# Ten small alternating loads in place of five for each input tile of a dynamic convolution

## The chip, the cores and the metric

The kernel runs on one core of one Trainium2 chip. The metric is device time in microseconds (us) of the whole program, median of the runs. The time before is 4310.91 us (3 runs, 4304.75 to 4322.37).

## The reference

A 3x3 convolution whose kernel is mixed per sample by an attention over four kernels, then batch normalisation over all samples, and ReLU. x is 8 x 32 x 512 x 512 in float32 (268 MB).

```python
pooled = x.mean(axis=(2, 3))
att = jax.nn.softmax(pooled @ w_att.T + b_att, axis=1)
k_comb = jnp.einsum('bk,koiuv->boiuv', att, kernels)
out = conv(x[b], k_comb[b]) for each sample b     # 3x3, padding SAME
mean, var = out.mean(axis=(0, 2, 3)), out.var(axis=(0, 2, 3))
out = relu((out - mean) * gamma * rsqrt(var + 1e-5) + beta)
```

## The kernel before

The work has three stages: the channels of sample 0 are averaged, then the convolution runs over 8 samples of 32 tiles of 16 image rows, and last the raw result is read back, normalised and written. A tile of x holds 32 channels on each of four groups of partitions; the group g has every fourth row of the image, four or five rows of 2 KB per partition. Two buffers of x alternate. ScalarE rounds a tile to `head`, VectorE subtracts it to get `rest`, both make a shifted copy on the other half of the partitions, and TensorE takes three products of four taps for each of four banks, 48 matmuls a tile. The loads of tile n wait for `rest_ready` of tile n-2 (the buffer is then free); in the same queue (SyncE) behind them goes one 1 MB channel of the next sample, which ScalarE averages. The 1 MB of raw result of each tile leaves by ScalarE's queue. The last sample has no channel loads.

Of the kernel before, what the change touches and what calls it, by code (L numbers as in the profile page):

```python
# [15 lines left out]
def dynamic_conv_batchnorm_relu(  # L16
# [25 lines left out]

    B, CI, H, W = x.shape
    K, CO, _, KS, _ = kernels.shape
    assert (CI, CO, KS) == (32, 32, 3) and K * CO == P
    TAPS = KS + 1
    X = W // 2
    WIN = 8
    TILES = H // (2 * WIN)
    LOADED = WIN // 2 + 1  # L50
    PAIRS = 2
    G = P // CI
# [14 lines left out]
    with ExitStack() as ctx:  # L67
        def sb(name, shape, dt=F32):
            return ctx.enter_context(nc.sbuf_tensor(name, shape, dt))

        def sem(name):
            return ctx.enter_context(nc.semaphore(name))
# [13 lines left out]
        x_tile = sb("x_tile", [P, 2, LOADED, W])  # L86
# [25 lines left out]
        zeros = sb("zeros", [CI, W])  # L112
# [29 lines left out]
        x_loaded = [sem(f"x_loaded{i}") for i in range(2)]  # L142
# [65 lines left out]
        def fixed(v):  # L208
            return isinstance(v, int)
# [13 lines left out]
        def _(sp):  # L223
# [13 lines left out]
            def load_x(b, t, slot):  # L237


                top, bottom = fixed(t) and t == 0, fixed(t) and t == TILES - 1  # L240
                for g in range(G):
                    cuts = [(0, LOADED if g < 2 else LOADED - 1)]
                    if bottom and g == 1:
                        cuts = [(0, LOADED - 1), (LOADED - 1, LOADED)]
                    if not bottom and g == 0:
                        cuts = [(0, 1), (1, LOADED)]
                    for v0, v1 in cuts:
                        dst = x_tile[g * CI:(g + 1) * CI, slot, v0:v1, :]
                        if (top and g == 0 and v0 == 0) or (bottom and g == 1 and v0 == LOADED - 1):
                            src = zeros[:, :].unsqueeze(1)  # L250
                        else:

                            at = 2 * WIN * t + 4 * v0 - (4 if g == 0 else 0)
                            src = x[bass.ds(b, 1), :, bass.ds(at, 4 * (v1 - v0)), :]
                            src = src.rearrange("b c (v o) x -> (b c) v o x", o=4)[:, :, (g - 1) % 4, :]
                        sp.dma_start(dst, src).then_inc(x_loaded[slot], 16)  # L256


            with sp.Fori(1, CI // 4) as u:
# [4 lines left out]
            def tile(b, t, slot, channels):  # L264

                n = TILES * b + t
                if fixed(n) and n == 0:
                    sp.wait_ge(zeros_set, 2)
                if not fixed(n) or n >= 2:
                    sp.wait_ge(rest_ready, n - 1)  # L270
                load_x(b, t, slot)
                if fixed(b) and b == B - 1:
                    return
                for c, s in channels:
                    sp.wait_ge(pool_summed, CI * (b + 1) + c - 1)
                    load_channel(b + 1, c, 2 + s, pool_loaded[s])
# [52 lines left out]
            for i in range(2):  # L329
# [3 lines left out]
                b = (i + 1) * B // 2 - 1  # L333
# [29 lines left out]
        def split_view(t, slot):  # L363

            return t[:, slot, 0:WIN + 1:2, :].rearrange("p w (f c) -> p w f c", f=2)[:, :, :, 0:X]

        def x_view(slot):
            return x_tile[:, slot, :, :].rearrange("p w (c f) -> p w f c", f=2)
# [10 lines left out]
        def _(act):  # L379
# [14 lines left out]

            def split_head(b, t, slot):

                act.wait_ge(x_loaded[slot], 40 * (TILES * b + t - slot) + 80)
                nc.scalar.activation(split_view(head, slot), x_view(slot), ACT.Copy).then_inc(head_ready, 1)  # L398

            def split_w_head(b):  # L400

                act.wait_ge(w_sum_chain, W_SUM_STEPS * (b + 1))
                if not fixed(b) or b > 0:
                    act.wait_ge(w_head_used, b)
                nc.scalar.activation(w_head[:, :, :].rearrange("p s m -> p (s m)"), w_sum[:, :],
                                     ACT.Copy).then_inc(w_head_ready, 1)
# [27 lines left out]
            exponentials(0)  # L434
            act.wait_ge(zeros_set, 2)
            split_head(0, 0, 0)
            split_w_head(0)
            copy_head(0, 0)

            def step(b, t, slot, i):  # L440
                n = TILES * b + t
                other = 1 - slot
                if not (fixed(t) and t == 0):
                    copy_pair(n - 1, 1, other)
                    write_raw(b, t - 1, other, i)
                last = fixed(n) and n == B * TILES - 1
                if not last:

                    if fixed(t) and t == TILES - 1:
                        split_head(b + 1, 0, other)  # L450
                    else:
                        split_head(b, t + 1, other)
                    copy_head(n + 1, other)
                pool_next(b, t, slot)
                if not fixed(n) or n >= 2:

                    act.wait_ge(raw_written[slot], 8 * (n - slot))
                    act.wait_ge(stats_done, PAIRS * n - 2)
                copy_pair(n, 0, slot)
                if fixed(t) and t == TILES - 1:  # L460
                    if not (fixed(b) and b == B - 1):
                        split_w_head(b + 1)
                    copy_pair(n, 1, slot)
                    write_raw(b, t, slot, i)
# [319 lines left out]
```

## Time and profile before

| what | value |
|---|---|
| time, median of 3 | 4310.91 us |
| the profiled execution: its own time / its span | 4318.97 / 4316.9 us |
| PE busy | 2890.5 us (67%) |
| ACT busy | 2714.8 us (63%) |
| DVE busy | 2384.7 us (55%) |
| DMA queue q1 (SyncE's), share of 16 engines | 80.5% |
| DMA queue q10 (ScalarE's) | 15.2% |
| mean granted TensorE clock | 0.837 |

PE is TensorE, DVE VectorE, ACT ScalarE. The convolution ends at about 3005 us; until then PE is busy in nearly every slice, and the DMA engines are too. Behind it no matmul runs, and DMA alone is full.

### The profile page before, as it was taken

Reading aid. Unit: us, or ns where it says so; the run is one execution under the profiler, and the core shown is the slowest. Engines: PE = TensorE matmul, PEld = TensorE weight load, DVE = VectorE, ACT = ScalarE, POOL = GpSimd, SP = SyncE. Lnnn points to the kernel's source line nnn. Section 1 sums busy time; section 2 is a strip of 40 time slices with the busy share of each in tenths; the row PEclk is TensorE's granted clock in tenths of the full one; section 3 lists DMA queues with packets and bytes.
Section 4 is the critical chain, followed back from the end, with each engine's and each line's share of the span. In section 5 each row is a group of like instructions: output and inputs, shape, how many; then the busy total and the mean of one; then the engine's idle time right before and its main releaser. Section 6 shows DMA issues by size and latency. Waiting matters only on the chain.

```text
span 4316.9 us, 41784 instructions
## 1 busy us (share of the span) xinstructions
PE 2890.5 (67%) x12320; PEld 2312.6 (54%) x12320; DVE 2384.7 (55%) x2226; ACT 2714.8 (63%) x1826; POOL 4.5 (0%) x14
## 2 busy tenths in 40 slices
PE   0999999999999999999999999998000000000000
PEld 0888788787778877887777888886000000000000
DVE  2778878877887888887778888877000000000000
ACT  7777677777777777777777776554444444344445
POOL 0000000000000000000000000000000000000000
PEclk5999999999999999999999999999555555555555
DMA  9999999999999999999999997668999999999999
GB/s 366 295 292 293 266 294 290 284 299 290 269 312 294 291 271 299 296 277 288 284 268 301 293 296 224 196 198 291 403 404 398 399 403 406 404 403 408 406 409 392
DMA packets 332520, 1376.40 MB, mean 319 GB/s; under 512 B 37328, under 2 KB 37584, under 8 KB 250576
## 3 DMA queue, kind: packets, MB, share of 16 engines
q1 hardware_dynamic: 295632, 1107.68, 80.5%
q10 hardware_dynamic: 36864, 268.45, 15.2%
q8 instruction: 9, 0.15, 0.0%
q14 instruction: 15, 0.12, 0.0%
HBM read 838.06 MB, written 536.87 MB: 319 GB/s over the span
## 4 chain that ended last, share of the span: by engine, by line
PE 41%; DMA 36%; ACT 7%; SPq 5%; issue 5%; DVE 5%; ACTq 0%; DVEq 0%
PE ps L743 41%; DMA out_dram<-arena 20%; DMA x_tile<-in_x_dram 15%; ACT arena L497 4%; DVE rest L585 3%; ACT head L398 3%; SPq L256 2%; SPq L297 2%; DMA arena<-in_x_dram 2%; SPq L304 1%; DVE stats L604 0%; DVE rest L599 0%; DVE sample_mv L618 0%; DVE w_sum L569 0%; DVE rest L595 0%
## 5 line engine op out<-in xcount | busy, mean ns | idle before, releaser
L743 PE MATMUL ps<-head,w_head 128*128 128x512 f32 x4096 | 1124.3, 396 | 18.7 <-DVE head L592 18.5
L743 PE MATMUL ps<-rest,w_head 128*128 128x512 f32 x4096 | 1124.7, 396 | 8.4 <-DVE rest L599 7.5
L743 PE MATMUL ps<-head,w_rest 128*128 128x512 f32 x4096 | 1121.4, 395 | 0.6 <-DVE w_rest L578 0.5
L585 DVE TENSOR_TENSOR rest<-x_tile,head 128x2560 fp32r<-128x2560 f32 x256 | 723.4, 2826 | 496.6 <-ACT head L398 495.8
L743 PEld LDWEIGHTS ps<-head,w_head 128*128 128x128 f32 x4096 | 769.5, 189 | 210.3 <-issue 28.4
L743 PEld LDWEIGHTS ps<-rest,w_head 128*128 128x128 f32 x4096 | 766.0, 188 | 207.5 <-DVE rest L599 27.8
L743 PEld LDWEIGHTS ps<-head,w_rest 128*128 128x128 f32 x4096 | 770.9, 188 | 186.1 <-DVE w_rest L578 2.0
L398 ACT ACTIVATE head<-x_tile 128x2560 fp32r<-128x2560 f32 x256 | 644.8, 2519 | 341.2 <-DMA x_tile<-in_x_dram 249.3
L418 ACT ACTIVATE arena<-ps 128x1024 f32<-128x1024 f32 x512 | 515.2, 1016 | 422.5 <-PE ps L743 420.5
L604 DVE BATCH_NORM_STATS2 stats<-arena 128x512 f32 (+1 forms) x1024 | 633.0, 681 | 14.4 <-ACT arena L418 6.6
L381 ACT ACTIVATE arena<-arena 128x2048 f32<-128x2048 f32 x256 | 490.3, 1916 | 35.2 <-DMA arena<-in_x_dram 30.7
L497 ACT ACTIVATE arena<-ahead,unit_shift,unit_scale 128x2048 f32<-128x2048 f32 x128 | 275.9, 2206 | 375.3 <-DMA out_dram<-arena 372.3
L412 ACT ACTIVATE head<-head 64x2072 fp32r<-64x2072 f32 x256 | 496.5, 1940 | 8.1
L595 DVE CAST rest<-rest 64x2072 fp32r<-64x2072 f32 x256 | 316.2, 1235 | 8.1
L599 DVE CAST rest<-rest 64x2072 fp32r<-64x2072 f32 x256 | 315.8, 1234 | 8.1
L592 DVE CAST head<-head 64x2072 fp32r<-64x2072 f32 x256 | 315.8, 1233 | 8.0
L497 ACT ACTIVATE arena<-head,unit_shift,unit_scale 128x2048 f32<-128x2048 f32 x64 | 138.0, 2206 | 183.4 <-DMA out_dram<-arena 183.4
L497 ACT ACTIVATE arena<-rest,unit_shift,unit_scale 128x2048 f32<-128x2048 f32 x32 | 69.1, 2209 | 93.7 <-DMA out_dram<-arena 93.7
L497 ACT ACTIVATE arena<-x_tile,unit_shift,unit_scale 128x2048 f32<-128x2048 f32 x32 | 69.0, 2206 | 90.5 <-DMA out_dram<-arena 90.5
L713 PE MATMUL ps<-sums,ones 128*128 128x32 f32 x16 | 2.8, 255 | 82.9 <-ACT arena L381 82.9
L713 PEld LDWEIGHTS ps<-sums,ones 128*128 128x128 f32 x16 | 3.1, 203 | 83.9 <-ACT arena L381 83.2
L539 DVE TENSOR_SCALAR pooled<-ps 128x32 f32<-128x32 f32 x8 | 1.5, 185 | 83.8 <-PE ps L713 83.8
(67 smaller groups left out, 162.8 us busy)
## 6 DMA issues: line engine op xcount, KB each, us to landing
arena<-in_x_dram SPq DMA_DIRECT2D x256, 1024.0 KB, 11.8
raw_conv<-arena ACTq DMA_DIRECT2D x256, 1024.0 KB, 9.5
out_dram<-arena SPq DMA_DIRECT2D x256, 1024.0 KB, 12.5
x_tile<-in_x_dram SPq DMA_DIRECT2D x768, 256.0 KB, 5.9
ahead<-raw_conv SPq DMA_DIRECT2D x128, 1024.0 KB, 9.9
x_tile<-in_x_dram SPq DMA_DIRECT2D x256, 320.0 KB, 5.4
head<-raw_conv SPq DMA_DIRECT2D x64, 1024.0 KB, 9.8
x_tile<-raw_conv SPq DMA_DIRECT2D x32, 1024.0 KB, 9.7
```

Of the source, the lines that this page charges most:

```text
L256: sp.dma_start(dst, src).then_inc(x_loaded[slot], 16)
L381: nc.scalar.activation(arena[:, slot, :], arena[:, slot, :], ACT.Copy, accum_out=sums[:, bass.ds(c, 1)]).then_inc(pool_summed, 1)
L398: nc.scalar.activation(split_view(head, slot), x_view(slot), ACT.Copy).then_inc(head_ready, 1)
L412: nc.scalar.activation(to, of, ACT.Copy).then_inc(odd_head_low_ready, 1)
L418: nc.scalar.activation(raw_tile[:, slot, 4 * half:4 * half + 4, :].rearrange("p w c -> p (w c)"), ps[:, bank:bank + 2, :].rearrange("p a n ...
L497: nc.scalar.activation(norm_tile[:, so, f, :, :, :], source[:, f, :, :, :], ACT.Relu, bias=unit_shift[:, c], scale=unit_scale[:, c]).then_ ...
L585: nc.vector.tensor_tensor(split_view(rest, slot), x_view(slot), split_view(head, slot).bitcast(F32), ALU.subtract).then_inc(rest_ready, 1)
L592: nc.vector.tensor_copy(to, of).then_inc(odd_head_up_ready, 1)
L595: nc.vector.tensor_copy(to, of).then_inc(odd_rest_ready, 1)
L599: nc.vector.tensor_copy(to, of).then_inc(odd_rest_ready, 1)
L604: last = nc.vector.bn_stats(stats[:, bass.ds(4 * t + 2 * half + a, 1), :].rearrange("p o s -> p (o s)"), raw_tile[:, slot, 4 * half + 2 * ...
L743: last = nc.tensor.matmul(ps[:, 4 * slot + bank, :], w[:, s, :], part[:, slot, 2 * bank:2 * bank + 2, at:at + X], start=(i == 0 and s == 0 ...
```

## The change

Each input tile is loaded by ten transfers of one or two rows per partition (eleven for the first tile of a sample), in the order of the groups 0, 2, 1, 3, so that successive transfers go to the lower and the upper half of the partitions in turn. Before, it was five, of one, four or five rows, in the order 0, 0, 1, 2, 3. Packets of data stay at one image row of 2 KB. The wait of ScalarE counts the new number of signals.

```diff
-                for g in range(G):
-                    cuts = [(0, LOADED if g < 2 else LOADED - 1)]
-                    if bottom and g == 1:
-                        cuts = [(0, LOADED - 1), (LOADED - 1, LOADED)]
-                    if not bottom and g == 0:
-                        cuts = [(0, 1), (1, LOADED)]
-                    for v0, v1 in cuts:
...
+                def rows(g, v0, v1):
+                    dst = x_tile[g * CI:(g + 1) * CI, slot, v0:v1, :]
...
+                        at = 2 * WIN * t + 4 * v0 - (4 if g == 0 else 0)
+                        src = x[bass.ds(b, 1), :, bass.ds(at, 4 * (v1 - v0)), :]
+                        src = src.rearrange("b c (v o) x -> (b c) v o x", o=4)[:, :, (g - 1) % 4, :]
+                    sp.dma_start(dst, src).then_inc(x_loaded[slot], 16)
+
+                for v in range(0, LOADED - 1, 2):
+                    for g in (0, 2, 1, 3):
+                        if top and g == 0 and v == 0:
+                            rows(g, 0, 1)
+                            rows(g, 1, 2)
                         else:
...
+                            rows(g, v, v + 2)
+                for g in (0, 1):
+                    rows(g, LOADED - 1, LOADED)
...
-                act.wait_ge(x_loaded[slot], 40 * (TILES * b + t - slot) + 80)
+                act.wait_ge(x_loaded[slot], x_count(b, t, slot))
...
+            def x_count(b, t, slot):
+
+                first = 16 if slot == 0 else 0
+                return (TILES // 2 * 160 + first) * b + 80 * (t - slot) + 160 + first
```

## Rows read from the trace of the kernel before

**Rows 1.** Windows: start:end, length, busy us (x instructions) by engine, PEclk, DMA share, GB/s.
```profile
1300.00:1700.00 400.00, 397.91 (x1699) 318.03 (x1698) 326.79 (x300) 297.50 (x217) 0.00 (x0) 1.00 0.96 290
2100.00:2500.00 400.00, 395.20 (x1680) 313.91 (x1679) 323.32 (x298) 293.81 (x213) 0.00 (x0) 1.00 0.96 287
2500.00:2980.00 480.00, 479.96 (x2061) 386.95 (x2060) 394.35 (x361) 297.99 (x197) 0.00 (x0) 1.00 0.77 224
3200.00:3400.00 200.00, 0.00 (x0) 0.00 (x0) 0.00 (x0) 81.93 (x38) 0.00 (x0) 0.50 1.01 398
```

**Rows 2.** Waits of 500 to 2800 us, and SyncE's queue in one tile.
```profile
ACT head L398 <- DMA x_tile<-in_x_dram: 245.9, 114, 4.7
...
602.67 2.85 SPq L256 DMA_DIRECT2D x_tile<-in_x_dram  x5
```

**Rows 3.** The page: packets in all, and issues of the four- and five-row loads.
```profile
DMA packets 332520, 1376.40 MB, mean 319 GB/s; under 512 B 37328, under 2 KB 37584, under 8 KB 250576
...
x_tile<-in_x_dram SPq DMA_DIRECT2D x768, 256.0 KB, 5.9
```

More of the change, by code:

```diff
@@ L240, in load_x @@
                 top, bottom = fixed(t) and t == 0, fixed(t) and t == TILES - 1
-                for g in range(G):
-                    cuts = [(0, LOADED if g < 2 else LOADED - 1)]
-                    if bottom and g == 1:
-                        cuts = [(0, LOADED - 1), (LOADED - 1, LOADED)]
-                    if not bottom and g == 0:
-                        cuts = [(0, 1), (1, LOADED)]
-                    for v0, v1 in cuts:
-                        dst = x_tile[g * CI:(g + 1) * CI, slot, v0:v1, :]
-                        if (top and g == 0 and v0 == 0) or (bottom and g == 1 and v0 == LOADED - 1):
-                            src = zeros[:, :].unsqueeze(1)
-                        else:
[L253 to L256, printed above, removed]
+                def rows(g, v0, v1):
+                    dst = x_tile[g * CI:(g + 1) * CI, slot, v0:v1, :]
+                    if (top and g == 0 and v0 == 0) or (bottom and g == 1 and v0 == LOADED - 1):
+                        src = zeros[:, :].unsqueeze(1)
+                    else:
+                        at = 2 * WIN * t + 4 * v0 - (4 if g == 0 else 0)
[7 more added lines that the diff above has]
+                            rows(g, 1, 2)
+                        else:
+                            rows(g, v, v + 2)
+                for g in (0, 1):
+                    rows(g, LOADED - 1, LOADED)
             with sp.Fori(1, CI // 4) as u:
```

## The prediction

> Where the change acts, TensorE is nearly dense at the full clock, and the DMA engines are nearly full beside it. While channels of the next sample are loaded, PE gets through 1680 to 1699 matmuls in 400 us, 4.20 to 4.25 per us; in the last sample, without those loads and at a DMA share of 0.77, it gets through 2061 in 480 us, 4.29 per us [rows 1]. The difference, some 1.6% of the 2400 us of the loaded part, is about 39 us. That is the most that better input loads can return: the last sample and the normalisation, full of 1 MB transfers at 398 GB/s, hold nothing for them.
>
> A tile takes about 11.36 us (48 matmuls at 4.224 per us), of which the DMA engines are busy 10.9. Two 1 MB transfers at 398 GB/s take 5.3; the 1.18 MB of x has the other 5.6, hence 210 GB/s, half the rate. ScalarE waits for it often, 245.9 us in 114 times [rows 2]. Those transfers go to 32 partitions each, one group after the other, while the fast ones cover all 128. If the narrow target is part of the low rate, alternating halves helps; 15% off 5.6 us is 0.8 us a tile and empties most of the stalls. PE had slack behind most of these waits, so I count 20 to 25 us of the 39.
>
> Issue grows from 2.85 us for five to about 5.7 us for ten, within the 11.36 us, and a tile's loads begin over 10 us ahead of their use: no cost by itself.
>
> The strongest way to slower: there are about 16 small packets per transfer (37,328 under 512 B [rows 3]), one for each engine, and five more transfers add five of them a tile. At an estimated 0.1 us each that is 0.5 us on top of 10.9, over the present period once gaps are counted; some 0.25 us over 224 tiles is 55 us, thus 4366 us.
>
> I predict 4292 us, range 4264 to 4360; faster 0.43, within 0.5% 0.31, slower 0.26.

## The result and the profile after

The kernel with the change takes 4284.94 us (median of 11 runs, 4277.82 to 4288.55), beside 4304.99 us for the kernel before in the same measurement (4288.77 to 4351.31). The ratio over all runs is 0.9938, with a 95% interval of 0.9912 to 0.9964: 0.62% faster. It is that of the means, 4284.4 and 4311.1 us; the medians alone differ by 20.1 us, 0.47%, since the kernel before has its longer runs far out.

| | before | after |
|---|---|---|
| span of the profiled execution | 4316.9 us | 4285.0 us |
| the last copy out of PSUM in the convolution starts | 3005.20 us | 2972.60 us |
| DMA queue q1, share of 16 engines | 80.5% | 73.2% |
| ScalarE waits for x, 500 to 2800 us | 245.9 us in 114 waits | 5.9 us in 6 waits |
| mean granted TensorE clock | 0.837 | 0.836 |

The whole difference lies in the convolution: it ends 32.6 us earlier in the profiled pair, whose spans differ by 31.9 us. (The profiled execution before was a long one, 14 us over its median.) The windows of the kernel after, in the columns of [rows 1]:

```profile
1300.00:1700.00 400.00, 399.96 (x1718) 322.22 (x1717) 329.59 (x304) 300.09 (x218) 0.00 (x0) 1.00 0.88 292
2100.00:2500.00 400.00, 399.97 (x1717) 322.27 (x1716) 329.54 (x303) 302.03 (x219) 0.00 (x0) 1.00 0.88 293
100.00:2500.00 2400.00, 2397.75 (x10275) 1931.63 (x10276) 1975.87 (x1810) 1805.59 (x1305) 0.00 (x0) 1.00 0.88 293
...
3200.00:3400.00 200.00, 0.00 (x0) 0.00 (x0) 0.00 (x0) 83.16 (x39) 0.00 (x0) 0.50 1.01 408
```

The long window of the kernel before, beside the third line:

```profile
100.00:2500.00 2400.00, 2380.58 (x10135) 1901.58 (x10136) 1949.22 (x1786) 1775.67 (x1287) 0.00 (x0) 1.00 0.97 289
```

PE now gets through 1717 or 1718 matmuls in 400 us, where [rows 1] had 1680 to 1699, and the DMA share there is 0.88 in place of 0.96, while more bytes pass. The last stage is as it was: 408 GB/s in this window beside 398, and 404 in both kernels over 3100 to 4200 us.

The waits of the kernel after from 500 to 2800 us (engine and line, whom it waited for: us in total, times, longest us; five of its rows), the answer to [rows 2]:

```profile
ACT arena L427 <- PE ps L752: 425.7, 205, 4.5
ACT head L402 <- ACT arena L427: 143.6, 200, 1.0
ACT head L402 <- DMA x_tile<-in_x_dram: 5.9, 6, 1.6
PEld ps L752 <- DVE rest L608: 3.8, 11, 0.5
PEld ps L752 <- issue: 2.5, 6, 0.4
```

ScalarE now waits for its own earlier turn and for PE; TensorE's weight loads wait 3.8 us for the last VectorE copy, 26.5 us before. So TensorE sets the pace. The chain of waits shows the same, between 1000 and 1400 us, first before and then after:

```profile
by line: PE ps L743 51.2%; DMA x_tile<-in_x_dram 29.5%; DVE rest L585 6.4%; ACT head L398 5.0%; SPq L256 3.7%; issue 1.8%; DVE rest L599 0.6%; DVE stats L604 0.6%; DVE w_sum L569 0.4%; DVE rest L595 0.4%; DVE head L592 0.3%; DVE w_rest L578
```

```profile
by line: PE ps L752 100.0%; PE ps L722 0.0%; issue 0.0%
```

SyncE's queue in two tiles of the kernel after, with its channel load (start us, us, what), against [rows 2]:

```profile
1108.92 5.42 SPq L250 DMA_DIRECT2D x_tile<-in_x_dram  x10
1114.71 0.35 SPq L228 DMA_DIRECT2D arena<-in_x_dram  x1
1119.99 4.87 SPq L250 DMA_DIRECT2D x_tile<-in_x_dram  x10
```

And the page of the kernel after, against [rows 3]: packets, SyncE's queue, and the x loads (count, KB each, us to landing).

```profile
DMA packets 353141, 1376.59 MB, mean 321 GB/s; under 512 B 57936, under 2 KB 58192, under 8 KB 271184
q1 hardware_dynamic: 316240, 1107.76, 73.2%
x_tile<-in_x_dram SPq DMA_DIRECT2D x2040, 128.0 KB, 2.6
x_tile<-in_x_dram SPq DMA_DIRECT2D x512, 64.0 KB, 2.9
```

The small packets grew from 37,328 to 57,936, by 16 for each of the 1,288 transfers more. The single packets in the trace give their price. Between 100 and 2500 us the 4-byte packets of SyncE's queue take 14 ns on average before and 10 ns after. The 2 KB packets of x take 144 ns on average before (median 151) and 117 ns after (median 84). In the kernel before their times fall in two heaps: 75 to 90 ns, which 29% of them took before and 68% after, and one around 160 ns; 150 to 170 ns took 37% before and 2% after.

The landings in the trace tell what ScalarE sees. I took for each tile the first issue of its x loads and the last of the signals that it waits for (tiles 8 to 221, without those at a sample's edges), and for each channel load of 1 MB the time between the first and the last of its 16 signals, one per DMA engine:

| | tile of x, first issue to last signal, mean (90th percentile) | spread of the 16 signals of a channel load, mean |
|---|---|---|
| before | 13.9 us (18.0) | 5.5 us |
| after | 9.0 us (11.3) | 1.6 us |

Before, 14 of the 16 signals of a channel load came on average within 1.7 us, the 15th after 3.4 and the last after 5.5 us. In 45% of the channel loads no signal came more than 3 us behind the first, in 43% one or two did, and in the others more. The stores of the raw result, which go by ScalarE's queue, had their 16 signals within 1.5 us on average in the same kernel (1.4 us after), so what lags is the work of SyncE's queue.

### The profile page after: what moved, and what is told of

Same layout as the page of the kernel before. It is cut to its first block, busy times and chain, and to the rows that moved or that the text cites. A ratio compares the mean times of both kernels' runs of the same rounds, so it can differ in the third digit from the quotient of the medians.

```text
span 4285.0 us, 45476 instructions
## 1 busy us (share of the span) xinstructions
PE 2875.1 (67%) x12320; PEld 2316.3 (54%) x12320; DVE 2385.1 (56%) x2226; ACT 2719.5 (63%) x1826; POOL 4.5 (0%) x14
## 2 busy tenths in 40 slices
DMA packets 353141, 1376.59 MB, mean 321 GB/s; under 512 B 57936, under 2 KB 58192, under 8 KB 271184
## 3 DMA queue, kind: packets, MB, share of 16 engines
q1 hardware_dynamic: 316240, 1107.76, 73.2%
## 4 chain that ended last, share of the span: by engine, by line
PE 67%; DMA 22%; ACT 4%; issue 4%; SPq 3%; DVE 0%; ACTq 0%; DVEq 0%
PE ps L752 67%; DMA out_dram<-arena 20%; ACT arena L506 4%; SPq L301 2%; DMA arena<-in_x_dram 2%; SPq L308 1%; ACTq L67 0%; DVE sample_mv L627 0%; DVE rest L594 0%; DVE w_sum L578 0%; ACT arena L385 0%; SPq L228 0%; PE ps L722 0%; ACTq L499 0%; DVE stats L613 0%
```

## The experiments

Each ratio compares with runs of the kernel before on the same chip; its median moves between 4303 and 4329 us from chip to chip, so ratios are to be read rather than times. They come from the runs as a whole and not from the two medians; the medians alone give 1.0020, 0.9952, 0.9942 and 1.0018 for the four experiments in turn. "Changes of half" counts how often, within a tile, a transfer goes to the other 64 partitions than the one ahead of it: once in the kernel before, eight times after (the order is 0, 2, 1, 3, 0, 2, 1, 3, 0, 1, and only the last step stays in its half).

### Only the cuts

The ten transfers, group by group, as the kernel before had its five:

```diff
-                for v in range(0, LOADED - 1, 2):
-                    for g in (0, 2, 1, 3):
+                for g in range(G):
+                    for v in range(0, LOADED - 1, 2):
...
-                for g in (0, 1):
-                    rows(g, LOADED - 1, LOADED)
+                    if g < 2:
+                        rows(g, LOADED - 1, LOADED)
```

> The ten small transfers of a tile are issued group by group (0, 0, 0, 1, 1, 1, 2, 2, 3, 3), the order of the kernel before, so only the cuts differ from before and only the order differs from after. Theory A (neighbouring transfers on different halves of the partitions share the DMA engines' time better, the cuts only serve the alternation): the gain goes; DMA share of 100 to 2500 us 0.96 or more (0.97 before, 0.88 after), ScalarE waits 200 us or more for x between 500 and 2800 us, and the kernel takes 4300 to 4330 us. Rival B (the smaller pieces themselves are served faster or interleave better with the other transfers, the order does nothing): DMA share 0.88 to 0.90, waits for x under 20 us, 4285 us.

Measured: 4311.61 us, ratio 1.0022 (0.9984 to 1.0060). Window, wait for x and chain (1000 to 1400 us):

```profile
100.00:2500.00 2400.00, 2380.08 (x10154) 1904.28 (x10155) 1955.40 (x1791) 1782.31 (x1290) 0.00 (x0) 1.00 0.94 289
```

```profile
ACT head L402 <- DMA x_tile<-in_x_dram: 153.4, 67, 4.2
```

```profile
by line: PE ps L752 72.7%; DMA x_tile<-in_x_dram 14.5%; SPq L250 4.8%; DVE rest L594 3.5%; ACT head L402 3.2%; issue 1.9%; DVE rest L608 0.3%; DVEq L613 0.1%; PE ps L722 0.0%; DVE rest L604 0.0%; DVE head L601 0.0%; DVEq L611 0.0%
```

The gain is gone, as theory A has it, and PE's count is that of the kernel before (10135 in the same window). Two of its numbers missed: the DMA share came out at 0.94 and the wait at 153 us. So the cuts alone do shorten the packets (2 KB of x: 132 ns on average), and a tile is there after 13.0 us on average, but with a 90th percentile of 17.6 us. The time stays all the same; that this is too late too often is the likely reason.

### Only the order

The five transfers of the kernel before, with one edit:

```diff
-                for g in range(G):
+                for g in (0, 2, 1, 3):
```

> The five large transfers of before, in the order of the groups 0, 0, 2, 1, 3, so only the order differs from before. Theory A as far as the order alone does it: DMA share falls to 0.88 to 0.92 and the time to 4285 to 4290 us; if the transfers must also be short for two halves to be in work at once, the share stays between, 0.92 to 0.96, and the waits for x are 30 to 200 us, 4288 to 4305 us. Rival B (the pieces' size): nothing changes, share 0.97, waits near 246 us, 4305 us.

Measured: 4282.21 us, ratio 0.9947 (0.9910 to 0.9984).

```profile
100.00:2500.00 2400.00, 2396.91 (x10264) 1927.81 (x10265) 1972.30 (x1806) 1801.23 (x1302) 0.00 (x0) 1.00 0.95 292
```

```profile
ACT head L398 <- DMA x_tile<-in_x_dram: 59.4, 40, 3.4
```

```profile
by line: PE ps L743 100.0%; PE ps L713 0.0%; issue 0.0%
```

The order alone (three changes of half) brings the whole measurable gain. The 2 KB packets of x took 137 ns on average, against 144 before: the share at 75 to 90 ns stayed where it was (30%), and the slow heap moved to about 145 ns. The share and the wait are those expected of an order that needs short transfers as well, but the time is below that case's 4288 us. The DMA share is 0.95, above that of the cuts alone, yet a tile takes 11.4 us from first issue to last signal on average (median 9.0, against 13.4 with the cuts alone), and the chain holds no DMA in this stretch. So the wait that is left, 59.4 us, lies at least there in ScalarE's slack. Rival B, for which the order does nothing, is out.

### Half as many changes of half

```diff
-                    for g in (0, 2, 1, 3):
+                    for g in (0, 1, 2, 3):
```

> The ten small transfers of after in the order 0, 1, 2, 3, 0, 1, 2, 3, 0, 1: two to the lower half, two to the upper, and so on, so half as many changes of half in a tile with the same cuts. Theory A: part of the gain stays, DMA share 0.90 to 0.94, waits for x 20 to 150 us, 4286 to 4300 us. Rival B: as after, share 0.88, waits under 20 us, 4285 us.

Measured: 4278.28 us, ratio 0.9933 (0.9899 to 0.9967).

```profile
100.00:2500.00 2400.00, 2396.72 (x10268) 1929.99 (x10269) 1974.91 (x1808) 1804.47 (x1304) 0.00 (x0) 1.00 0.90 293
```

```profile
ACT head L402 <- DMA x_tile<-in_x_dram: 20.0, 12, 3.2
```

With four changes of half the wait and the share come between after and before, at the low end of what theory A expected. Its time missed, 4278 us in place of 4286 to 4300: two transfers to one half and then two to the other do as much as eight changes. A gap is left, since the group of 32 partitions changes at every transfer here too.

### Another group each time, within one half

The order 0, 1, 0, 1, 0, 1, then 2, 3, 2, 3:

```diff
-                for v in range(0, LOADED - 1, 2):
-                    for g in (0, 2, 1, 3):
+                for half in ((0, 1), (2, 3)):
+                    for v in range(0, LOADED - 1, 2):
+                        for g in half:
```

> The ten small transfers of after in the order of the groups 0, 1, 0, 1, 0, 1, 2, 3, 2, 3: the group of 32 partitions and the image row change at every transfer, the half of the partitions once in a tile. Theory A, narrowed to the half: no better than the cuts alone in the order of before (there ScalarE waited 153 us for x between 500 and 2800 us, the 16 signals of a channel load were spread over 4.4 us on average, and the time was 1.002 of before): waits 120 us or more, spread 3.5 us or more, 4300 to 4320 us. Rival C (it is enough that successive transfers go to another group of 32 partitions, or read another image row): as after, waits under 30 us, spread 1.6 to 2 us, 4280 to 4285 us.

Measured: 4336.87 us beside 4328.92 us for the kernel before on that chip, ratio 1.0049 (1.0009 to 1.0089), by the medians alone 1.0018.

```profile
100.00:2500.00 2400.00, 2364.59 (x10027) 1876.23 (x10028) 1925.37 (x1766) 1753.12 (x1272) 0.00 (x0) 1.00 0.97 285
```

```profile
ACT head L404 <- DMA x_tile<-in_x_dram: 314.7, 116, 4.5
```

```profile
by line: PE ps L754 38.8%; DMA x_tile<-in_x_dram 32.2%; SPq L250 8.8%; DVE rest L596 7.8%; ACT head L404 6.3%; issue 4.0%; DVE sample_mv L629 0.9%; DVE stats L615 0.6%; DVE rest L606 0.3%; DVE rest L610 0.3%; ACT arena L429 0.3%; ACTq L438 
```

Rival C is out: changing the group of 32 partitions at every transfer, with the same pieces and the same number, gains nothing over the kernel before, and by its interval it is slightly slower. Waits of 314.7 us and a spread of 5.5 us are what theory A expected (120 us or more, 3.5 us or more); its time missed, 4337 us in place of 4300 to 4320, on a chip where the kernel before takes longer too. A tile takes 15.5 us to arrive. The transfers are those of the previous kernel, each to another group than the one ahead; what tells the two orders apart is the changes between the lower 64 and the upper 64 partitions, one in a tile here and four there.

### The six kernels side by side

From the packets and signals of the traces, between 100 and 2500 us, as above: 2 KB packets of x that took 75 to 90 ns and 150 to 170 ns, the mean time from the first issue of a tile to its last signal, and the mean spread of a channel load's 16 signals.

| kernel (changes of half) | at 75-90 / 150-170 ns | tile arrives | spread | ratio |
|---|---|---|---|---|
| before (1) | 29% / 37% | 13.9 us | 5.5 us | 1 |
| another group, one half (1) | 40% / 20% | 15.5 us | 5.5 us | 1.0049 |
| only the cuts (1) | 48% / 16% | 13.0 us | 4.4 us | 1.0022 |
| only the order (3) | 30% / 22% | 11.4 us | 3.6 us | 0.9947 |
| half as many changes (4) | 53% / 9% | 8.9 us | 1.8 us | 0.9933 |
| after (8) | 68% / 2% | 9.0 us | 1.6 us | 0.9938 |

Shorter pieces speed up packets with any order, but the spread and the ratio go with the changes of half, and so in the main does the tile's arrival. In the two kernels with ten pieces and one change more engines lag than in the kernel before: the 14th of the 16 signals of a channel load came after 2.5 us with only the cuts and after 4.1 us within one half, 1.7 us before.

## Why the prediction was right, and where its reasoning slipped

The forecast was 4292 us, 0.4% faster, from input tiles that arrive sooner; 4284.94 us was measured, 0.62% faster over all runs (ratio 0.9938, 0.9912 to 0.9964), 0.47% by the medians. The forecast started from 4310.91 us, the median of three runs; over eleven it is 4304.99 us, and that is 6 of the 7 us by which 4292 was too high.

**The main cause.** Input transfers that alternate between the lower and the upper 64 partitions reach the buffers sooner, so ScalarE, VectorE and TensorE behind them hardly stall: ScalarE's waits for x fell from 245.9 to 5.9 us between 500 and 2800 us. Changing only the order of the five old transfers gave a ratio of 0.9947 (0.9910 to 0.9984). Cutting them into ten in the old order gave 1.0022 (0.9984 to 1.0060). The ten pieces with the group changed each time, but the half only once in a tile, gave 1.0049 (1.0009 to 1.0089). So the half is what the time depends on, neither the piece's size nor the group of 32 partitions.

**What bounds the stage.** The prediction read it from matmuls per microsecond: 4.22 with the channel loads, 4.29 without, a ceiling of 39 us for better loads. This held. Between 100 and 2500 us PE did 10135 matmuls before and 10275 after, 4.28 per us, and the convolution ended 32.6 us earlier in the profiled pair.

**The share of the ceiling that comes back.** The prediction counted 20 to 25 us of the 39, because PE had slack behind most waits. The profiled pair gave 32.6 us, with a long execution of the kernel before (4318.97 us); the means differ by 26.8 us and the medians by 20.1 us. So the term has the right size, though nothing in the prediction worked out how much slack there was. The kernel before scatters from 4289 to 4351 us, and the kernel after only from 4278 to 4289 us; that the gain depends on how often the old one stalls in a run fits this, but only one execution of each was profiled.

**The rate of the x loads.** The prediction put x at 5.6 us of DMA time in a tile, 210 GB/s, half of the rate of the wide transfers, and guessed at 15%, or 0.8 us, from alternating. The packets' own times correct both. A tile of x is 576 packets of 2 KB, 36 per engine, and at 144 ns on average they took 5.2 us before (228 GB/s) and at 117 ns 4.2 us after, 1.0 us less; the two 1 MB transfers took 5.7 us before and 5.6 after, not 5.3. So x was put 0.4 us too high and its saving 0.2 us too low. The order alone saved 0.2 us (137 ns), the cuts alone 0.4 us (132 ns): both have a part in the packets, though only the order has one in the time. Before the change 29% of the packets took about 84 ns, and 37% took 150 to 170 ns, half that rate. Sixteen engines at 160 ns a packet make 205 GB/s, at 84 ns 390 GB/s. The Trainium skill says in "SBUF — State Buffer", section "Door 1: The DMA port swizzle", that partitions 0 to 31 reach only eight of the sixteen ports of the memory, that 0 to 63 reach no more, and that this holds a transfer to about 218 GB/s. The slow packets' 205 GB/s and the 228 GB/s of all of them lie near that, and alternation within one half gained nothing, as that rule has it.

**Where the step was wrong in its reasoning.** It held the average DMA time in a tile to be what stalls ScalarE ("15% off 5.6 us ... empties most of the stalls"). The average does not tell it: the cuts alone took the DMA share from 0.97 to 0.94 and gained nothing that could be measured, the order alone took it only to 0.95 and gained it all. So the stalls went as forecast, but for another reason than the smaller average, and in this the forecast was lucky. What goes with the time is when the last engine is done with a tile. From the first issue to the last signal a tile took 13.9 us on average before, 9.0 after, 11.4 with the order alone and 13.0 with the cuts alone; the 90th percentiles are 18.0, 11.3, 16.4 and 17.6 us, the medians 16.2, 8.6, 9.0 and 13.4 us. The last of the sixteen signals of a 1 MB channel load, in the same queue behind the tile, came 5.5 us behind the first on average before, 1.6 after, 3.6 with the order alone and 4.4 with the cuts alone. ScalarE waits for all of a tile's signals, sixteen for each transfer, and so for the slowest engine, and the mean share of sixteen hides it. This is read from six traces, not set by an experiment of its own.

**A rule that said otherwise.** In "DMA: Bandwidth & Descriptors", section "Rules for kernel authors", the Trainium skill says of two transfers to disjoint partition halves that they serialize and that one should not bother. In the section "Can I just issue two DMAs to hit both halves?" of "SBUF — State Buffer" the Trainium skill gives 6% for it. By that figure an estimate of the saving would be 0.3 us of the 5.2 us of x in a tile. The order alone saved 0.2 us, close to that estimate; on top of the cuts the order saved 0.5 us (132 to 117 ns a packet). But the 0.2 us of the order alone came with 0.5% of the whole program. The measurement decides: in this nearly full queue the order is worth the bother, even where the mean rate hardly moves.

**Issue.** Forecast at 5.7 us for ten transfers and no cost; SyncE's queue shows 5.42 and 4.87 us in two tiles of 11.2. Right.

**The way to slower.** Five more small packets per engine and tile were feared at 0.1 us each, an estimate that no row gave. In the trace a 4-byte packet took 10 to 14 ns, so five are at most 0.07 us. The cuts alone, which carry all of these packets, cost nothing that could be measured (ratio 1.0022, 0.9984 to 1.0060).

**Open.** Where the second speed arises was not seen directly; that the ports of the memory are the cause is inferred from the half being the unit. The trace doesn't name the engine of a packet, so which engines lag, and why in the kernel before it was mostly one or two, is open too.

## What to carry to other kernels

When, as here, transfers cover only part of the partitions and the DMA engines are nearly full, order them so that neighbours go to different halves, 0 to 63 and 64 to 127, before touching their sizes: it is a one-line edit. Look at the last signal of a transfer and at the spread of its sixteen, not at the mean DMA share. And measure how far the engine behind is from its own pace in a stretch without the load: that is the ceiling, 39 us here, of which 20 us by the medians and 33 us in the profiled pair came back.

## What the hardware showed that was not expected

- Two speeds of the same 2 KB packet, about 84 and about 160 ns; how many take the slow one depends on the order and the size of the transfers (37% at 150 to 170 ns before, 2% after; with the order alone 22%, and the slow heap moved to about 145 ns).
- With a mean DMA share of 0.97, the last of the sixteen signals of a channel load came 5.5 us behind the first on average, while 14 came within 1.7 us; the stores in ScalarE's queue were spread over 1.5 us only. With the new order and cuts it was 1.6 us for the channel loads.
- The small packets are cheap: 20,608 more of them, at 10 to 14 ns each, cost nothing that shows in the time.
- Fewer waits also made the time steadier: a range of 11 us over 11 runs after, 63 us before. That the waits are the reason was not tested.
